# Layer 0's begin: scales over another DMA queue, a gate taken in the next block, two partial sums in other buffers

### Which function is being tuned?

```python
x = L0_attn_hidden_states                                  # [1, 1024, 512]
mod = (_silu(L0_c) @ L0_wmod).reshape(L0_c.shape[0], 6, 1, -1)
sa, ca, ga, sb, cb, gb = (mod[:, 0], mod[:, 1], mod[:, 2], mod[:, 3], mod[:, 4], mod[:, 5])
ga = (2 * (ga >= 0) - 1) * jnp.maximum(jnp.abs(ga), 0.25)
h = _layernorm(x, axis=-1) * (1 + ca) + sa
x = x + ga * _L0_attn_ref(h, scales_q, scales_k, scales_v, scales_o, qw_q, qw_k, qw_v, qw_o)
...
def _dequant_matmul(x, qw, scales):                        # groups of 128 rows share a scale
    w = (qw.astype(jnp.float32) - ZERO) * jnp.repeat(scales, GS, axis=0)
    return x @ w
```

### Which lines change?

Five edits. (1) The three broadcast loads of the first scales are issued by SP, behind the three modulation loads, and no longer by ScalarE. (2) In this layer norm the gate's row lies in bank 3 instead of 6, and every fourth transpose in bank 6 instead of 3. (3) VectorE takes the gate at the begin of the attention's block, in two buffers of that block; GpSimd waits for it before it multiplies the output scales. (4) The second halves of the first q and k are summed, and turned by the rope, in the second halves of `probs` 0 and 2. (5) The copy of q 1's second half no longer waits for a rope.

```diff
-    def __init__(self, nc, mem, ctx, name, layer, parts, wmod_dram):
+    def __init__(self, nc, mem, ctx, name, layer, parts, wmod_dram, row_bank=6, gate_later=False):
...
-        self.multiply(pe, n, silu_rows, self.mem.bank[6]).then_inc(self.mem.modulation["row_made"], 1)
+        self.multiply(pe, n, silu_rows, self.mem.bank[self.row_bank]).then_inc(self.mem.modulation["row_made"], 1)
...
-        product = self.mem.bank[6]
+        product = self.mem.bank[self.row_bank]
...
+    turn_banks = [mem.bank[b] for b in ((0, 1, 2, 6) if modulation.row_bank == 3 else range(4))]
...
-            if has_gate and not gate_first:
+            if has_gate and not gate_first and not modulation.gate_later:
                 modulation.take_gate(dve, gate, sign, size)
...
         def first_loads(sp):
             for n in (0, 1, 2):
                 modulation.load(sp, n)
+            for n, (name, arrived) in enumerate((("q", q_in), ("k", k_in), ("v", v_in))):
+                sp.dma_start(first_scale[:, n, :, :], scales[name][:, 0:HD0].unsqueeze(0).broadcast_to([P, KT, HD0])
+                             ).then_inc(arrived, 16)
...
             load_kv(act, "v", 0)
-            for n, (name, arrived) in enumerate((("q", q_in), ("k", k_in), ("v", v_in))):
-                act.dma_start(first_scale[:, n, :, :], scales[name][:, 0:HD0].unsqueeze(0).broadcast_to([P, KT, HD0])
-                              ).then_inc(arrived, 16)
...
-            modulation = Modulation(nc, mem, first, "mod0a", 0, (0, 1, 2), wmod)
+            modulation = Modulation(nc, mem, first, "mod0a", 0, (0, 1, 2), wmod, row_bank=3, gate_later=True)
...
+        gate_sign, gate_size = sb("gate_sign", [P, D]), sb("gate_size", [P, D])
...
+        def sum_of(key):
+
+            name, n, b = key
+            if n == 0 and b == 1 and name != "v":
+                return probs[:, 0 if name == "q" else 2, half(1)]
+            return sums[name][:, half(b)]
...
-            x, y = sums[name][:, half(b)], turned_q[who]
+            x, y = sum_of(key), turned_q[who]
...
             pool.wait_ge(tables_in, 64)
+            modulation.wait_gate(pool, 2)
...
+            modulation.take_gate(dve, 2, gate_sign, gate_size)
             dve.wait_ge(tables_in, 64)
...
-                if name == "q" and n:
+                if name == "q" and n and (n, b) != (1, 1):
                     act.wait_ge(*roped(("q", n - 1, b)))
...
-                nc.scalar.activation(sums[name][:, half(b)], bank(("part", key, 0))[:, :], ACT.Copy, scale=scale
+                nc.scalar.activation(sum_of(key), bank(("part", key, 0))[:, :], ACT.Copy, scale=scale
```

More of the change, by code:

```diff
@@ L117 @@
 class Modulation:
-    def __init__(self, nc, mem, ctx, name, layer, parts, wmod_dram):
+    def __init__(self, nc, mem, ctx, name, layer, parts, wmod_dram, row_bank=6, gate_later=False):
         self.nc, self.mem, self.layer, self.parts, self.wmod_dram = nc, mem, layer, parts, wmod_dram
+        self.row_bank, self.gate_later = row_bank, gate_later
         self.w = ctx.enter_context(nc.sbuf_tensor(name + "_w", [P, len(parts), KT, D], F32))
@@ L310, in _ @@
                 for t in range(TPH):
-                    last = nc.tensor.transpose(mem.bank[i % 4][:, t * P:(t + 1) * P],
+                    last = nc.tensor.transpose(turn_banks[i % 4][:, t * P:(t + 1) * P],
                                                normed[:, half * TPH + t, k * P:(k + 1) * P], mem.ident[:, :])
@@ L332, in _ @@
                 affine = dict(scale=scale_col[:, k:k + 1], bias=shift_col[:, k:k + 1])
-                nc.scalar.activation(h[:, i % 4, :], mem.bank[i % 4][:, :], ACT.Identity, **affine
+                nc.scalar.activation(h[:, i % 4, :], turn_banks[i % 4][:, :], ACT.Identity, **affine
                                      ).then_inc(modulated.sem, 1)
                 if i % 2 == 0:
-                    nc.scalar.activation(mem.hT[0][:, k, half * HALF:(half + 1) * HALF], mem.bank[i % 4][:, :],
+                    nc.scalar.activation(mem.hT[0][:, k, half * HALF:(half + 1) * HALF], turn_banks[i % 4][:, :],
                                          ACT.Identity, **affine).then_inc(hi_done.sem, 1)
```

### What does the profiler show before the change?

How to read it: one execution, slowest core, us unless ns; L and a number is a source line. 1 busy time by engine, 2 the same in 40 slices (tenths; PEclk the granted TensorE clock), 3 DMA queues, 4 the chain that set the end, 5 groups by cost and what they waited for, 6 DMA issues and landing times. The chain is left out here.

```text
span 1816.1 us, 28445 instructions
## 1 busy us (share of the span) xinstructions
PE 1668.0 (92%) x10115; PEld 1340.3 (74%) x10115; DVE 1193.4 (66%) x2924; ACT 1008.8 (56%) x2229; POOL 726.4 (40%) x656
## 2 busy tenths in 40 slices
PE   3899999999999999999997699997869999999778
PEld 2689989989999999998885588784745555554557
DVE  5667677677777777767667633345886677773475
ACT  2377787877777778777773311102216666666231
POOL 3187575765757667575540300000542222211200
PEclk8899999999999999999999899998959999999989
DMA  6100100100001100010002211005000000000021
GB/s 187 37 13 13 35 24 19 30 29 20 25 18 30 30 19 24 14 29 24 13 13 60 95 53 53 14 0 184 1 1 1 1 1 1 1 1 1 30 45 47
DMA packets 72356, 56.06 MB, mean 31 GB/s; under 512 B 23022, under 2 KB 54446, under 8 KB 72218
## 3 DMA queue, kind: packets, MB, share of 16 engines
q1 hardware_dynamic: 69050, 52.68, 9.8%
q10 hardware_dynamic: 3168, 1.57, 0.4%
HBM read 52.14 MB, written 2.10 MB: 30 GB/s over the span
## 5 line engine op out<-in xcount | busy, mean ns | idle before, releaser
L735 PEld LDWEIGHTS psum<-a_probsT,a_v 128*128 128x128 f32 x2304 | 295.0, 191 | 25.4 <-issue 3.8
L735 PE MATMUL psum<-a_probsT,a_v 128*128 128x128 f32 x2304 | 299.6, 275 | 1.7 <-ACT a_probsT L944 1.6
L834 DVE CUSTOM_DVE_ANT_0 psum<-psum,a_keys_allowed 128x128 f32<-128x128 f32 (+7 forms) x256 | 195.8, 765 | 83.7 <-PE psum L77 75.0
L927 ACT ACTIVATE a_probs<-psum,a_neg_max 128x128 f32<-128x128 f32 (+7 forms) x256 | 190.8, 745 | 66.9 <-DVE a_neg_max L834 58.7
L1815 ACT ACTIVATE a_probsT<-psum 128x512 f32<-128x512 f32 (+3 forms) x384 | 174.3, 497 | 86.8 <-PE psum L1652 62.6
L936 ACT ACTIVATE a_probs<-a_probs,a_row_inv 128x128 f32<-128x128 f32 (+7 forms) x256 | 201.2, 786 | 21.7 <-DVE a_row_inv L841 21.4
L599 POOL TENSOR_TENSOR a_turned_pool<-a_q_sum,a_sine 64x512 f32<-64x512 f32 x62 | 79.3, 1280 | 290.1 <-DVE a_q_sum L820 289.0
L864 DVE TENSOR_TENSOR a_ctxT_lo<-psum,a_ctxT_hi 128x128 fp32r<-128x128 f32 x256 | 73.8, 288 | 172.8 <-ACT a_ctxT_hi L950 172.7
L944 ACT COPY a_probsT<-psum 128x512 f32<-128x512 f32 (+3 forms) x384 | 173.4, 488 | 19.2 <-PE psum L723 17.2
L854 DVE SCALAR_TENSOR_TENSOR a_sumT<-psum,a_scale_o,a_sumT 128x512 f32<-128x512 f32 x248 | 173.6, 742 | 0.9 <-PE psum L749 0.8
L723 PE MATMUL psum<-ident,a_probs 128*128 128x128 f32 x1152 | 169.0, 274 | 0.3 <-ACT a_scale_o L975 0.2
(11 more groups left out here) (335 smaller groups left out, 3953.6 us busy)
## 6 DMA issues: line engine op xcount, KB each, us to landing
a_raw_o<-in_L_attn_qw_o SPq DMA_DIRECT2D x32, 256.0 KB, 2.7
a_raw_q<-in_L_attn_qw_q SPq DMA_DIRECT2D x31, 256.0 KB, 3.3
mod1b_w<-in_L_wmod SPq DMA_DIRECT2D x4, 1024.0 KB, 12.1
mod0a_w<-in_L_wmod SPq DMA_DIRECT2D x3, 1024.0 KB, 13.0
mod0b_w<-in_L_wmod SPq DMA_DIRECT2D x3, 1024.0 KB, 7.5
f_raw<-in_L_ffn_down_w SPq DMA_DIRECT2D x10, 256.0 KB, 3.0
f_raw<-in_L_ffn_gate_w SPq DMA_DIRECT2D x10, 256.0 KB, 3.3
f_raw<-in_L_ffn_up_w SPq DMA_DIRECT2D x10, 256.0 KB, 3.6
```

The lines of the kernel that those rows point to most:

```text
L735: last = nc.tensor.matmul(bank(use)[:, 0:P], v[:, g % 2, j, :], probsT[:, u % 2, j, :], start=(j == 0), stop=(j == i))
L834: nc.vector.tensor_tensor_reduce(out=scores, in0=scores, in1=keys_allowed[:, S - (i + 1) * P:S], scale=-1.0, scalar=-MASKED, op0=ALU.add, ...
L927: nc.scalar.activation(probs[:, u % 3, 0:(i + 1) * P], score[u % 2][:, 0:(i + 1) * P], ACT.Exp, bias=neg_max[:, h % 2, i:i + 1], scale=-1. ...
```

### How fast was the old version?

| what | us |
|---|---|
| median of 3 runs | 1822.72 |
| lowest and highest of them | 1822.62, 1823.06 |
| the profiled execution | 1818.26 |
| its span, from the first to the last instruction | 1816.1 |

### What was predicted before the run?

TensorE is full from 110 us, so savings in the gappy or half-clock begin should reach the end: scales 5.5 + gate 2.65 + halves 2.7 = 10.85 us, from 1822.72 to 1811.9 us; 8-in-10 range 1808.0 to 1818.5.

### Faster or slower?

New time over old: 0.9956, so close to no change.

The changed kernel took 1814.38 us (median of 6 runs, 1811.52 to 1818.33) where the kernel before took 1822.89 beside it: a ratio of 0.9956, 95% interval 0.9941 to 0.9970, that is 5.5 to 10.8 us less. A second measurement, further down, gave 0.9967 (0.9955 to 0.9979). The forecast was 1811.9, its range 1808.0 to 1818.5. The time lies in this range, though above the forecast's own of 1810.4 to 1813.4, and the begin shows that the largest term of the sum did not come.

A forecast was written before the change was run, and what follows sets the result against it.

The forecast's parts named there:

- the forecast's own: Range of the main forecast for the whole kernel, with some 1.5 us for the landing: 1810.4 to 1813.4; chance 0.52.
- Scales, 5.5 us: Start of the modulation: scales over SP's queue at 301 packets per us, modulation at 26.6 instead of 32.15.
- crawling scales: Rival at the scale loads: 135 packets per us, modulation at 32.9, 4.6 us gained in all, 1818.1; chance 0.15.
- the queue makes no difference: Rival at the scale loads: v lands at 31.6 as now, 5.35 us remain, 1817.4; chance 0.08.
- the forecast's places: Signs in the begin: first weights at about 22.8, 24.4 and 26.1, TensorE's first projection near 40.
- Floor by the columns at 25.1: Before the modulation: columns wait for TensorE's products and are there at 25.1, at most 7.05 us gained.
- Conversions kept at 12.88 us: From first modulation to last hT_lo: 12.88 us kept, as GpSimd's splits run beside VectorE's conversion as now.
- Gate, 2.65 us: Block's end: four VectorE instructions leave it, 2.65 us gained, hidden before the first rope where VectorE waits.
- Clock at the block's start: TensorE at the attention block's start: left as is; full clock up to 1.8 us more, longer slow part 0.5 less.
- Halves, 2.7 us: First units of head 0: second halves in probability buffers remove waits, 2.7 us gained, bounds 0 and 3.1.
- The sum: Whole kernel: 5.5 + 2.65 + 2.7 = 10.85 us gained, median 1811.9 us.

The follow-up runs named there:

- A second measurement: The unchanged changed kernel measured once more beside the kernel before: 1814.69 us, ratio 0.9967 (0.9955 to 0.9979).
- the 512 other rows: Changed kernel with the three scale tables filled from 512 different rows of the modulation's matrix; only trace places read, first projection at 39.68 us.
- the gate alone: Kernel before with only the gate taken in the attention's block and the other bank for its row: ratio 0.9989 (0.9977 to 1.0001).
- the product version: Changed kernel without broadcast loads: each table's 4 rows go to one partition and TensorE spreads them by a product with ones: 1808.58 us, 0.9931 of before.

### Why was the prediction right or wrong?

- **Scales, 5.5 us: wrong.** The failed step is the rate of the 1536 packets. I chose 301 packets per us, because the engines were full in that stretch, over 135 in another whose engines were mostly idle. Measured: the table of v, issued at 10.65, landed 20.4 us later at 31.05, so the 1536 packets took 10.05 us behind the 21.0 of the forecast, 153 per us and not 301. The idle stretch was the crawl itself: all three loads had been issued by 16.35, so it did not lack work; that the engines waited for reads there is inferred. Two rivals lie on either side of what the trace shows, the v weight at 31.09 and the modulation 0.53 us earlier: "crawling scales" (0.15), which put it 0.8 later, and "the queue makes no difference" (0.08), which left the v weight at 31.6. The rule of the Trainium skill that the prediction set beside the latter (DMA: Bandwidth & Descriptors, Issuing engines are not separate DMA queues) agrees: with the other queue the landings moved by about 1 us, and the issue left ScalarE. With pieces that do not collide, the forecast's places hold: first weights at 22.21, 23.09 and 24.10 (22.8, 24.4 and 26.1 forecast) and a first projection at 39.68 (near 40).
- **Floor by the columns at 25.1: nearly right.** They were there at 25.80; the products took 9.60 us instead of 8.76.
- **Conversions kept at 12.88 us: right in number (12.64), wrong as a constant.** They carry 3.3 us from GpSimd's splits (12.64 against 9.32 where the splits are over). An earlier modulation moves further into the splits: with the 512 other rows it started 6.08 us earlier and the first projection came 4.91 earlier.
- **Gate, 2.65 us: right.** 2.87 at the border; the gate alone gives 0.9989 at the end (0.9977 to 1.0001), and it is hidden in front of the rope as argued.
- **Clock at the block's start, 0 (bounds -0.5 to +1.8): taken too surely.** It was -0.83 in the profiled execution, below the lower bound, and +0.43 in the later one. The bound itself was worked out wrongly: by the prediction's rows the products take 3.6 us at full clock, and 6.0 us at 0.53 do only 3.2 of them, so that the rope comes some 6.4 us after the first product, 1.0 later and not 0.5. The 1.8 that I put on full clock is nearly what the product version shows (5.40 to 3.77 us).
- **Halves, 2.7 us (bounds 0 to 3.1): right.** 3.08 in the changed kernel, 2.63 in its second trace, 3.35 from rope to rope alone, just above the bound, with the waits of 7.80 and 5.03 us gone. Between the two ropes VectorE idles 4.35 us in the changed kernel instead of 6.80; TensorE's wait for the copy of v, which the forecast named, is 2.85.
- **The sum.** The begin gained 5.89 us instead of 10.85. By the prediction's own way that makes 1822.72 - 5.89 = 1816.8; measured were 1814.4 and 1814.7. The 2 us between lie inside both intervals. At the feed-forward's first product the two traces of the changed kernel are 5.87 and 6.91 us ahead of before, so up to 1 of them may be the change; the rest is within the spread of the code behind it. That the time lies inside the range is luck as far as the scales go: the range was wide enough to take in their failing, and the medians lie some 2 us below what the begin accounts for.

### What carries over to other kernels?

A DMA stretch with few packets and idle engines is no proof of a lack of work: look at what is queued, and time one piece. Before a broadcast load is moved to another queue, change what it reads; here the other queue brought about one microsecond in the begin and none at the end, while twelve pieces of 512 bytes spread by TensorE brought some 5 us beyond the changed kernel (the feed-forward begins at 1011.21 instead of 1016.53 and 1015.49; ratios to before of 0.9931 beside 0.9956 and 0.9967), part of it because the conversions no longer ran beside GpSimd's splits. And a stage's duration is worth keeping in a sum only if the neighbours that slow it stay where they are.

### What did the runs show that was not expected?

- 128 partitions reading the same 4 pieces: when the pieces lie 4 or 16 KB apart, SP's queue moved 213 to 515 packets from 21 to 24 us (72 to 199 ns each) and the v weight started at 29.82 to 33.32; with pieces 1 or 12 KB apart it moved 1346 and 1373 (about 40 ns) and the v weight started at 23.76 and 24.66.
- VectorE's copy of 128x512 into hT_hi takes 428 ns alone and 824 to 952 in the mean of stages that run in part beside GpSimd's splits, its subtraction 692 and 973 to 1060.
- TensorE began the attention's block at the lower clock level (first product 0.76 to 0.77 us) after 4.37 to 6.82 us of idling, at full clock (0.47 us) after 0.33 to 3.31, and in one trace in between (0.61 us) after 3.70; after 0.33 to 0.50 it kept a granted 1.00 up to the first rope, after 2.34 to 3.31 the mean fell to 0.65 to 0.68.
